# Routed rows with a destination number: scattered outputs and plain loads for the combination

**Profiler page.** How to read it: one execution, slowest core, us unless ns; L and a number is a source line. 1 busy time by engine, 2 the same in 40 slices (tenths; PEclk the granted TensorE clock), 3 DMA queues, 4 the chain that set the end, 5 groups by cost and what they waited for, 6 DMA issues and landing times.

```text
span 3499.5 us, 61147 instructions
## 1 busy us (share of the span) xinstructions
PE 2749.4 (79%) x20957; PEld 1886.5 (54%) x20957; DVE 2435.5 (70%) x6063; ACT 1604.8 (46%) x5581; POOL 955.9 (27%) x1063
## 2 busy tenths in 40 slices
PE   3668888888888888869999999999999983888000
PEld 2435555555555555546666666666666662666000
DVE  3558788887888878836777777777777765766333
ACT  2337666676766666623333333333333331777000
POOL 0000000000000000022333333333333332666777
PEclk9979999999999999979999999999999985999555
DMA  7110000110001100034444444444444441555555
GB/s 191 34 31 25 25 25 25 32 29 25 25 25 31 30 25 25 21 91 137 144 155 144 148 155 149 145 153 152 144 147 146 145 129 55 175 179 181 163 169 162
DMA packets 241954, 349.18 MB, mean 100 GB/s; under 512 B 40155, under 2 KB 202519, under 8 KB 237423
## 3 DMA queue, kind: packets, MB, share of 16 engines
q1 hardware_dynamic: 199151, 263.87, 24.6%
q0 software_dynamic: 39360, 79.55, 7.9%
q10 hardware_dynamic: 3136, 1.84, 0.2%
HBM read 189.13 MB, written 155.96 MB: 99 GB/s over the span
## 4 chain that ended last, share of the span: by engine, by line
PE 17%; DMA 14%; DVE 10%; POOL 7%; issue 6%; SPq 1%; ACT 1%; DVEq 0%; POOLq 0%
PE wide L1860 7%; DMA arena<-h_rows 6%; POOL arena L784 5%; DMA arena<-routed_rows,rowi 2%; DMA expert_queries<-arena 2%; POOL arena L752 2%; DMA arena<-expert_queries,qidx 2%; PE wide L1896 2%; DVE arena L1418 1%; DVE arena L1416 1%; DMA arena<-expert_rows,ypos_u 1%; DVE arena L1415 1%; PE bank_p L1867 1%; DVE stA L1430 1%; PE wide L2028 1%
## 5 line engine op out<-in xcount | busy, mean ns | idle before, releaser
L860 ACT ACTIVATE arena<-arena 128x165 f32<-128x165 f32 x1536 | 646.0, 424 | 225.9 <-DVE arena L1223 225.7
L1217 DVE TENSOR_TENSOR arena<-wide,decay 128x990 f32<-128x990 f32 x256 | 302.5, 1182 | 181.3 <-PE wide L1711 180.1
L703 POOL COPY arena<-arena 128x192 f32<-128x192 f32 x128 | 40.9, 351 | 1179.7 <-DVE arena L1239 1179.7
L1860 PE MATMUL wide<-ow,arena 128*110 128x256 f32 x1536 | 349.8, 385 | 8.8 <-DVE arena L1418 5.6
L1860 PEld LDWEIGHTS wide<-ow,arena 128*110 128x110 f32 x1536 | 267.1, 177 | 79.9 <-DVE arena L1418 17.5
L1223 DVE TENSOR_REDUCE arena<-arena 128x6 f32<-128x990 f32 x256 | 300.0, 1172 | 0.1
L860 ACT ACTIVATION_READ_ACCUMULATOR arena<-arena 128x1 f32 x1536 | 290.6, 189 | 0.0
L752 POOL DMA_INDIRECT arena<-expert_queries,qidx x192 | 199.9, 1041 | 191.2 <-DMA expert_queries<-arena 145.4
L1867 PE MATMUL bank_p<-qw,arena 128*110 128x512 f32 x384 | 201.0, 649 | 56.5 <-DVE arena L1317 56.5
L756 POOL TENSOR_TENSOR rsB<-veB,neghalf 110x3 f32<-110x3 f32 x32 | 49.0, 1531 | 616.5 <-DVE veB L1471 616.5
L784 POOL DMA_INDIRECT arena<-expert_rows,ypos_u x192 | 197.3, 1028 | 67.0 <-issue 54.8
(11 more groups left out here) (270 smaller groups left out, 6373.9 us busy)
## 6 DMA issues: line engine op xcount, KB each, us to landing
expert_queries<-arena SPq DMA_DIRECT2D x96, 440.0 KB
masks<-onehot_rows SPq DMA_DIRECT2D x32, 1320.0 KB, 8.0
rel_span<-arena SPq DMA_DIRECT2D x64, 493.5 KB, 3.8
expert_rows<-arena SPq DMA_DIRECT2D x180, 128.0 KB
arena<-h_rows SPq DMA_DIRECT2D x64, 330.0 KB
h_rows<-arena SPq DMA_DIRECT2D x32, 330.0 KB
arena<-rel_span SPq DMA_DIRECT2D x128, 82.5 KB
resid_rows<-resid SPq DMA_DIRECT2D x32, 330.0 KB
```

The costliest lines, as they stand in the source:

```text
L860: last = nc.scalar.activation(row, row, ACT.Exp, bias=lmax[:, place, 3 * (j % 2) + s:3 * (j % 2) + s + 1], scale=1.0, accum_out=sums[:, s, ...
L1217: nc.vector.tensor_tensor(lsc[:, place].rearrange("p s (h k) -> p h s k", h=2), both, same, ALU.mult).then_inc(ls_taken, 1)
L1860: i = mm(ACC[j // 2][0:TT, (j % 2) * D:(j % 2 + 1) * D], lhs(j), rhs, start=seq_start and j != 1, stop=last_, skip_group_check=True)
```

**Old kernel.**

| | before |
|---|---|
| time, median of 3 runs | 3506.21 us |
| profiled execution: time | 3501.35 us |
| profiled execution: span | 3499.5 us |
| TensorE busy in the span | 2749.4 us (79%) |
| VectorE busy | 2435.5 us (70%) |
| ScalarE busy | 1604.8 us (46%) |
| GpSimd busy | 955.9 us (27%) |
| DMA, mean of the span | 100 GB/s |

**Task.**

```python
h = tokens(x)                                # (64, 37, 256)
h = concatenate([h, txt], axis=1)            # (64, 165, 256)
h = h + latent_attention(layernorm(h))
s = layernorm(h)
x2 = s + mixture_of_attention(layernorm(s))  # 8 experts, 2 per token
# the feed-forward mixture: 16 experts, 2 per token
z = layernorm(x2)
g = top2_softmax(z @ gate_w)                 # (.., 16), two entries not zero
f = relu(einsum('bsd,edh->bseh', z, w1) + b1)
y = einsum('bseh,ehd,bse->bsd', f, w2, g) + einsum('bse,ed->bsd', g, b2)
out = h + x2 + y
```

**Patch.** Each routed row has one more word, the number of its place in a table in token order (`token_rows`); ScalarE therefore writes two normalized copies for each pair, with their numbers. The region of each expert is preceded by 128 pad rows, written at the start of the mixture stage, so that each tile is a run of 128 consecutive rows. SP loads a tile with one plain transfer at an address read from a register, into one of 8 buffers. GpSimd scatters the tile's outputs to the places that the rows carry. The combination loads the residual and the two outputs of a pair with plain transfers into one of 3 buffers. The tile map is computed on one partition.

```diff
-        routed_dram = nc.dram_tensor("routed_rows", [EF * tokens, D], U32)
-        expert_dram = nc.dram_tensor("expert_rows", [tiles * FT, D], F32)
+        routed_dram = nc.dram_tensor("routed_rows", [EF * (STRIDE + FT), ROW], U32)
+        token_dram = nc.dram_tensor("token_rows", [TOP * tokens + 2 * EF * FT, D], F32)
...
+            sp.dma_start(pads, t["pad_rows"][0:EF]).then_inc(pads_out, 16)
+            sp.dma_start(routed_dram[EF * STRIDE:EF * (STRIDE + FT), :].rearrange("(e p) w -> e p w", e=EF), t["pad_rows"][EF:2 * EF]).then_inc(pads_out, 16)
             every_step(sp, mixture_step)
...
-            sp.wait_ge(place_ready, pairs)
+            sp.wait_ge(x2_ready, pairs)
             sp.dma_start(b2b, t["L0_ffn_ff_b2"].partition_broadcast(128)).then_inc(b2_in, 16)
-            sp.dma_start(tnum, t["tile_numbers"][:, 0:tiles]).then_inc(b2_in, 16)
-            sp.dma_start(pnum, t["row_numbers"]).then_inc(b2_in, 16)
+            wait_all(sp, (map_ready, 1), (pads_out, 32), (routed, 16 * 6 * pairs))
             for k in range(tiles):
-                sp.wait_ge(y_ready, k + 1)
-                sp.dma_start(expert_dram[k * FT:(k + 1) * FT, :], ysb[:, k % 3, :]).then_inc(y_out[k % 3], 16)
+                if k >= 8:
+                    sp.wait_ge(y_out[k % 4], 16 * (k // 4 - 1))
+                r = sp.value_load(start_u[0:1, k:k + 1], min_val=0, max_val=EF * STRIDE + (EF - 1) * FT)
+                sp.dma_start(xg[:, k % 8, :].bitcast(U32), routed_dram[bass.ds(r, FT), :]).then_inc(x_got[k % 8], 16)
...
+            def load_residual(n):
+                if n >= 3:
+                    sp.wait_ge(finished, 16 * (n - 2))
+                sp.dma_start(rsd[:, n % 3], resid_dram[n * PAIR:(n + 1) * PAIR, :].rearrange("(c p) d -> p c d", p=TT)).then_inc(y_got[n % 3], 16)
+
+            def load_outputs(n):
+                for k in range(TOP):
+                    r = k * tokens + n * PAIR
+                    sp.dma_start(yrow[:, n % 3, k], token_dram[r:r + PAIR, :].rearrange("(c p) d -> p c d", p=TT)).then_inc(y_got[n % 3], 16)
...
+            for n in range(pairs):
+                sp.wait_ge(summed, 3 * n + 3)
                 if n:
-                    sp.wait_ge(summed, 3 * n)
-                    sp.dma_start(rows[(n - 1) * PAIR:n * PAIR, :].rearrange("(c p) d -> p c d", p=TT), rsd[:, (n - 1) % 2]).then_inc(finished, 16)
+                    sp.wait_ge(finished, 16 * n)
+                sp.dma_start(rows[n * PAIR:(n + 1) * PAIR, :].rearrange("(c p) d -> p c d", p=TT), rsd[:, n % 3]).then_inc(finished, 16)
+                if n >= 1 and n + 2 < pairs:
+                    load_residual(n + 2)
+                    load_outputs(n + 2)
             sp.wait_ge(finished, 16 * pairs)
...
                         pool.indirect_dma_start(routed_dram[:, :], bass.IndirectOffsetOnAxis(ap=rows_u[:, 3 * k + j:3 * k + j + 1], axis=0),
-                                                xnf[:, par, j, :].bitcast(U32), None).then_inc(routed, 16)
+                                                xnf[:, par, k, j, :].bitcast(U32), None).then_inc(routed, 16)
...
             for k in range(tiles):
-                if k >= 3:
-                    pool.wait_ge(x_turned, k - 2)
-                pool.indirect_dma_start(xg[:, k % 3, :].bitcast(U32), None, routed_dram[:, :],
-                                        bass.IndirectOffsetOnAxis(ap=rowi[:, k:k + 1], axis=0)).then_inc(x_got[k % 3], 16)
...
-                for k in range(TOP):
-                    pool.indirect_dma_start(yg[:, u % 4, k, :], None, expert_dram[:, :],
-                                            bass.IndirectOffsetOnAxis(ap=ypos_u[:, 6 * n + 3 * k + j:6 * n + 3 * k + j + 1], axis=0)).then_inc(y_got[u % 4], 16)
+                pool.wait_ge(y_ready, k + 1)
+                pool.wait_ge(x_got[k % 8], 16 * (k // 8 + 1))
+                pool.sem_inc(pool_turn, 1)
+                pool.indirect_dma_start(token_dram[:, :], bass.IndirectOffsetOnAxis(ap=xg[:, k % 8, D:ROW].bitcast(U32), axis=0),
+                                        ysb[:, k % 4, :], None).then_inc(y_out[k % 4], 16)
...
                     for j in range(3):
-                        last = nc.scalar.activation(xnf[:, 1 - par, j, :], x2[:, j, :], ACT.Identity, bias=nbB[:, j:j + 1], scale=rsB[:, j:j + 1])
-                    last.then_inc(xnf_ready, 1)
+                        nc.scalar.activation(xnf[:, 1 - par, 0, j, 0:D], x2[:, j, :], ACT.Identity, bias=nbB[:, j:j + 1], scale=rsB[:, j:j + 1]).then_inc(xnf_ready, 1)
+                    for j in range(3):
+                        nc.scalar.activation(xnf[:, 1 - par, 1, j, 0:D], x2[:, j, :], ACT.Identity, bias=nbB[:, j:j + 1], scale=rsB[:, j:j + 1]).then_inc(xnf_ready, 1)
+                    nc.scalar.copy(xnf[:, 1 - par, :, :, D:ROW].rearrange("p k j o -> p (k j) o").bitcast(U32), dest[:, n - 1, :, :].rearrange("p k (j o) -> p (k j) o", o=1)).then_inc(xnf_ready, 1)
...
+            for n in range(pairs):
+                dve.wait_ge(y_got[n % 3], 48 * (n // 3 + 1))
+                for j in range(3):
+                    row = rsd[:, n % 3, j, :]
+                    link(nc.vector.scalar_tensor_tensor(out=row, in0=yrow[:, n % 3, 0, j, :], scalar=keep[:, n, 0, j:j + 1], in1=row, op0=ALU.mult, op1=ALU.add))
```

More of the change, by code:

```diff
@@ L104, in early_fusion @@
         arena = sb("arena", [128, ARENA])
-        ends = {"early": 0, "latent": 0, "late": 0, "ffn": 0}
+        ends = {"early": 0, "latent": 0, "late": 0, "ffn": 0, "sum": 0}
         def within(when, shape):
@@ L135, in early_fusion @@
         tokens = images * SEQ
+        STRIDE = FT + tokens
+        ROW = D + 1
         tiles = (tokens * TOP + EF * (FT - 1)) // FT
-        routed_dram = nc.dram_tensor("routed_rows", [EF * tokens, D], U32)
-        expert_dram = nc.dram_tensor("expert_rows", [tiles * FT, D], F32)
+        routed_dram = nc.dram_tensor("routed_rows", [EF * (STRIDE + FT), ROW], U32)
+        token_dram = nc.dram_tensor("token_rows", [TOP * tokens + 2 * EF * FT, D], F32)
         h1_dram = nc.dram_tensor("h1_rows", [tokens, D], F32)
@@ L238, in early_fusion @@
         vmr = within("late", [128, 2, 2, 128])[0:2 * REM]
+        ends["ffn"] = ends["late"]
         qst = within("late", [128, 3, EA * 128])[0:TT]
@@ L281, in early_fusion @@
         gs = sb("gs", [TT, 3])
-        xnf = sb("xnf", [TT, 2, 3, D])
+        xnf = sb("xnf", [TT, 2, TOP, 3, ROW])
+        dest = sb("dest", [TT, pairs, TOP, 3])
         first = sb("first", [TT, 3, EF])
@@ L296, in early_fusion @@
         b2b = within("ffn", [128, EF, D])
[L297 to L316, removed]
+        xg = within("ffn", [128, 8, ROW])
         xT = within("ffn", [128, 2, HALF, FT])
@@ L319, in early_fusion @@
         hT = within("ffn", [128, 2, FT])
-        ysb = within("ffn", [128, 3, D])
-        rsd = within("ffn", [TT, 2, 3, D])
-        yg = within("ffn", [TT, 4, TOP, D])
+        ysb = within("ffn", [128, 4, D])
+        rsd = within("sum", [TT, 3, 3, D])
+        yrow = within("sum", [TT, 3, TOP, 3, D])
+        tnum = sb("tnum", [1, tiles])
+        past = sb("past", [1, tiles])
+        who = sb("who", [1, tiles])
+        start = sb("start", [1, tiles])
+        who_u = sb("who_u", [1, tiles], U32)
+        start_u = sb("start_u", [1, tiles], U32)
+        cnt_u = sb("cnt_u", [128, EF], U32)
+        cntf = sb("cntf", [128, EF])
+        ntile = sb("ntile", [128, EF])
+        upto = sb("upto", [128, 2, EF])
+        first_row = sb("first_row", [128, EF + 1])
+        step_c = sb("step_c", [128, EF])
         patch_in = sem("patch_in")
         w_in = sem("w_in")
-        bias_zero = sem("bias_zero")
-        pool_step = sem("pool_step")
         pool_turn = sem("pool_turn")
@@ L450, in early_fusion @@
         map_ready = sem("map_ready")
-        x_got = [sem(f"x_got{b}") for b in range(3)]
+        pads_out = sem("pads_out")
+        x_got = [sem(f"x_got{b}") for b in range(8)]
         x_turned = sem("x_turned")
         x_ready = sem("x_ready")
-        w_taken = sem("w_taken")
         w_ready = sem("w_ready")
@@ L459, in early_fusion @@
         y_ready = sem("y_ready")
[L460 to L463, removed]
+        y_out = [sem(f"y_out{b}") for b in range(4)]
+        y_got = [sem(f"y_got{b}") for b in range(3)]
         summed = sem("summed")
@@ L537, in _ @@
             load(ones[:], t["ones"])
+            load(tnum[:], t["tile_numbers"][0:1, 0:tiles])
+            load(dest[:].rearrange("p n k j -> p (n k j)"), t["token_numbers"])
             load(w2[:], t["L0_ffn_ff_w2"].rearrange("e h d -> h e d"))
@@ L645, in _ @@
             sp.wait_ge(h1_out, 16 * pairs)
-            sp.wait_ge(bias_zero, 1)
+            sp.wait_ge(zeroed, 7)
+            pads = bass.AP(routed_dram[:, :].tensor, 0, [[STRIDE * ROW, EF], [ROW, FT], [1, ROW]])
+            sp.dma_start(pads, t["pad_rows"][0:EF]).then_inc(pads_out, 16)
```

(141 more changed lines are left out.)

**Estimate beforehand.** The prediction took GpSimd's gathers to pace the final combination, with other terms in the stretches before it. Sum: 3506 - 88 - 14 - 10 + 10 + 15 = 3419, given as 3420 us, range 3370 to 3475.

**After the run.** The kernel now needs 1.4% less time.

The changed kernel takes 3458.74 us (median of 4 runs, 3447.13 to 3460.05) where the kernel before took 3512.01 us beside it: ratio 0.9855, 95% interval 0.9825 to 0.9885. The profiled execution has a span of 3458.3 us, 41.2 us less than before. The gain is smaller than forecast (86 us), and it is a balance of terms of both signs. The table cuts both spans at the same instructions: the first and last sum of the attention mixture (`x2`), the first and last bias addition of the tile loop (`ysb`), and the end.

What follows compares the result with a forecast made beforehand.

Steps and rivals of the forecast that it cites:

- Main cause: Combination, last 263.5 us: GpSimd's 192 indirect gathers, about 255 us with issue, set the pace; plain loads replace them.
- Size of that term: Combination: 43 MB at 287 GB/s would be 151 us, taken as 175 with landings, stores and turn-around; about 88 us go.
- The tile loop: Loop of 180 tiles, 270 us: only 10 us go, since VectorE's 61.5 us loss around reading the expert's number stays.
- eight prefetched buffers remove that: Tile loop: prefetching into eight buffers ends TensorE's 62.5 us wait for gathered rows.
- its way to a slower kernel: Tile loop: register read and buffer round trip pace a tile at 2.2 us, adding 126 us, ending at 3555; slower 0.08.
- Tables and tile map: Before the tiles: loads issued earlier and three map operations per expert instead of four, minus 14 us.
- Pads: Ahead of the first attention loads in SP's queue: 4.2 MB of pad rows at 287 GB/s, plus about 15 us.
- Second normalized copy: ScalarE, each of 32 pairs: about 1.57 us more, 51 us in all, mostly inside idle time, so plus 10 us.

**Why the prediction was right in its direction, too large in its size and wrong on the tile loop.**

The forecast was 3420 us, 86 us less; 3458.74 us came out, about 53 us less, inside the range of 3370 to 3475.

- **Main cause, right.** The forecast said that GpSimd's 192 indirect gathers, about 1.3 us each, pace the combination at the end, and that plain loads of the same bytes free it. The combination fell by 68.4 us, more than the whole gain. With only the gathers put back into the changed kernel, its stretch after the last bias addition of the tile loop went from 196.5 to 268.7 us and the kernel to 3537.7 us, slower than before the change. The Trainium skill, "Perfetto Trace Analysis", section "What 'DMA-bound' means", counts as one form of it a sequencer whose track is solid with DMA instructions, which stand for making descriptors and not for moving data. The traces agree: before the change GpSimd was busy with gathers for 197.3 of the 263.5 us of this stretch and spent 54.8 us more on issue between them, while the transfers ran at 165 GB/s (159 with the gathers put back); without gathers the same bytes went at 225, and at 265 with six pair buffers and two stores in flight.
- **Size of that term, too large by 20 us.** The forecast took 175 us, from a rate of 287 GB/s seen in a stretch of 10 us, plus turn-around; most of the bytes of that stretch were one table of 2048 KB loaded into all partitions, not rows loaded and stored in turn. Measured were 197 us. Three pair buffers and one store in flight held it back: with six buffers a pair took 5.2 us instead of 5.8 and the stretch 187.4 us; with two stores in flight besides, 170.0 us. There the transfers level off at 265 GB/s, not 287.
- **The tile loop, wrong in sign.** The failed step: "eight prefetched buffers remove that", that is, TensorE's 62.5 us of waiting for gathered rows, for a gain of 10 us. The figure was misread: 41.8 of the 62.5 us were one wait ahead of the first tile, while the map was made, and only 20.0 us lay in the loop. There the wait doubled to 40.3 us, and the loop grew by 20.9 us. A buffer of the changed kernel is held until the scatter of its outputs has landed, as the row numbers lie in it, while the buffer of a gather was free as soon as the rows were turned. One turn, scatter, load, matmuls, is 9.26 us in the one followed through the trace, and since TensorE turns two tiles ahead, only six of the eight buffers cover it. With 16 buffers, and otherwise only a wait that keeps two loads on one semaphore apart, TensorE waited for no tile inside the loop; the loop took 246.7 us, less than before the change, and the kernel 3426.6 us. The forecast had named this round trip, as its way to a slower kernel, but at 2.2 us a tile; it was 1.57. The Trainium skill, "DMA: Bandwidth & Descriptors", section "Anatomy of one DMA — SWDGE (gpsimd) path", puts most of a transfer's fixed time in the receipt of the write, ahead of its semaphore. The scatters that open this turn and the next took 2.85 and 3.39 us from issue to landing; no run here parts receipt from transfer.
- **Tables and tile map, right.** Minus 14 us forecast; from the last sum to the first bias addition 16.9 us went, with the 10.15 us wait for the tables and one operation of four per expert.
- **Pads, right.** Plus 15 us forecast, for 4.2 MB ahead of the first attention rows in SP's queue. VectorE's first wait of the attention mixture rose from 7.81 to 21.31 us; with the pads moved ahead of the latent attention it was 8.15 us. Some 4 us more had arisen before that wait, and the same code differs there by up to 12.6 us from run to run.
- **Second normalized copy, not settled.** Plus 10 us forecast, out of about 51 us of added ScalarE work. ScalarE's busy time in the mixture rose by 45.2 us (461.7 to 506.9), while its wait for TensorE that comes behind the copies fell from 49.9 to 19.3 us, so a good part of the added work fell into time in which ScalarE had waited. The mixture's steps grew by 5.6 us in all, but these steps took 1313 to 1336 us in traces of kernels that do not differ there, and no run took the copies away alone: neither the 10 nor the 5.6 us are shown.

Together the two misses, 31 us in the loop and 20 us in the combination, less some 5 us that the other three terms came out better by, are the 46 us between the 87 us that the forecast's terms add up to and the 41.2 us of the profiled spans.

**What to carry to other kernels.**

When a transfer moves off a slow engine, ask what now frees its buffer: a longer chain of landings needs more buffers, namely the round trip divided by the pace wanted, plus the tiles that the engines run ahead (here 9.26 us at 1.37 us make 7, and 2 more, so by this estimate eight were one short; nine were not run, 16 were enough). An indirect transfer that only permutes rows can be turned from the reader to the writer, where an engine has time to spare. A rate seen in one short stretch with other transfers is no forecast for a loop with few buffers. And a wait summed over a window may hold one long wait from before the loop: the longest ones have to be read apart before the sum is booked as the loop's.

**What the runs showed of the hardware that was not expected.**

A scatter by row numbers that lie as a 257th word in each row of the tile cost GpSimd 977 ns, like a gather with its numbers in a separate tile (959 ns). Reading a tile's address into a register and issuing its load took SP about 1.0 us while nothing held it back (eight tiles in 8.1 us), less than the 1.37 us a tile of the fastest loop, so this was not the pacer. And the plain transfers of 330 rows of 1024 bytes, three loads to one store, held 265 GB/s in two windows of 50 us, with two stores in flight, at a mean busy share of 0.75 of the DMA engines.
